# Attention units: m_sq between sine and cosine, var behind the scan, row statistics on both sides of bound; new orders at the start and end of the attention stage

## The edit

Loop: m_sq (ScalarE) goes from behind the cosine to between the two Sin; var (VectorE) from ahead of bound, in the next step, to behind the scan, in the same step as m_sq; in odd steps the first of two bn_stats goes ahead of bound, and in even steps it stays behind. End: units 61 and 63 project to the K and Q banks; the gate's key is made a step earlier and the top rounds go two a step, between var and final. Start: TensorE runs 19 matmuls on ones; fold(0) goes ahead of turn_weight(1); transposes go between the folds; ScalarE and VectorE take new orders; the first K and Q matmuls go ahead of the last transposes; setting restart and wo_g goes to step 1; copy_batch(1, 1) is issued later.

```diff
+        def out_banks(unit_step, lag):
+            return kq if unit_step is not None and unit_step >= UNITS - 4 + lag and (unit_step - lag) % 2 else pj
 # SyncE
-            for b in range(2):
-                copy_batch(b, b)
+            copy_batch(0, 0)
...
+                if s == -2:
+                    copy_batch(1, 1)
 # TensorE, projection
-                        wait(pe, final_done, 2 * u - 9 + t)
+                        if s == UNITS + 1:
+                            wait(pe, frac_done, UNITS)
+                        elif s is not None and s > UNITS + 1:
+                            wait(pe, final_done, 2 * u - 11 + t)
+                        else:
+                            wait(pe, final_done, 2 * u - 9 + t)
 # TensorE, step 0 and start
-                    pe.wait_ge(fold_done, 1)
-                    pe.wait_ge(split_done, 6)
+                    pe.wait_ge(split_done, 2)
...
+                    if s == 0:
+                        transposes(-1, 7, -1)
+                        turn_weight(3)
+                        pe.wait_ge(split_done, 6)
...
+            def warm(count):
+                for _ in range(count):
+                    pe.matmul(ps[6][:, 0:P], ones[:, :], ones[:, :], start=True, stop=True)
+            pe.wait_ge(dve_set, 1)
+            warm(13)
             pe.wait_ge(pool_set, 4)
             turn_weight(0)
+            warm(6)
+            fold(0)
             turn_weight(1)
-            fold(0)
...
+            transposes(-1, 5, -3)
             fold(1)
+            transposes(-1, 6, -2)
             turn_weight(2)
...
+            fold_bias(0)
+            fold_bias(1)
+            run_steps(pe, step, 0)
 # ScalarE
                     nc.scalar.activation(trig[:, p, 1], frac[:, p], ACT.Sin, scale=TWO_PI).then_inc(trig_done, 1)
+                    mean_square()
                     wait(act, abs_done, u + 1)
                     nc.scalar.activation(trig[:, p, 0], frac_abs[:, :, :], ACT.Sin, scale=-TWO_PI,
                                          bias=halfpi[:, 0:1]).then_inc(trig_done, 1)
-                if has(s, 4, UNITS + 4):
-                    wait(act, var_done, u - 5)
-                    wait(act, proj_mm, 2 * u - 6)
-                    nc.scalar.activation(m_sq[:, (m - 4) % 2, :], pj[:, :, D], ACT.Square, scale=1.0 / D
-                                         ).then_inc(msq_done, 1)
+                else:
+                    if s == UNITS:
+                        nc.scalar.preload_act_table_set("exp_and_others")
+                        act.wait_ge(gate_step, 1)
+                        nc.scalar.activation(gate, lg, ACT.Exp, scale=-1.0).then_inc(exp_done, 1)
+                    mean_square()
...
             turned_weight(0)
+            step(-1, 4, -4)
+            high_part(0)
             turned_weight(1)
-            high_part(0)
 # VectorE
-                if s is not None and s >= UNITS + 2:
-                    for r in range(3 * (s - UNITS - 2), 3 * (s - UNITS - 1)):
-                        top_round(r)
...
+                if s is not None and s > UNITS:
+                    variance(m - 1, u - 1)
+                    for r in range(2 * (s - UNITS - 1), 2 * (s - UNITS)):
+                        top_round(r)
+                if has_pair:
...
+                    if m % 2 == 1:
+                        row_stats(0)
                 if had_unit:
                     ...                                   # bound
+                if s is None or s >= 0:
+                    low_tokens(k, m, s)
                 if has_pair:
-                    for t in range(2):
-                        nc.vector.bn_stats(bn[:, i, t, :], x_sb[:, slot, 2 * i + t, :]).then_inc(bn_done, 1)
+                    if m % 2 == 0:
+                        row_stats(0)
+                    row_stats(1)
...                                                        # final, bn_aggr, frac, scan
+                if has(s, 4, UNITS):
+                    variance(m, u)
+                if s == UNITS:
+                        dve.wait_ge(lg_in, 32)
+                        nc.vector.scalar_tensor_tensor(out=lg, in0=lg, scalar=-87.0, in1=gate, op0=ALU.max, op1=ALU.add
+                                                       ).then_inc(gate_step, 1)
 # GpSimd: second_root() (ve2, rstd2) as before, but behind retr in steps above UNITS
```

More of the change, by code:

```diff
@@ L188, in build @@
         dve_passed, pool_passed = sem("dve_passed"), sem("pool_passed")
-        wt_mm, wt_done, vec_mm, vec_done, fold_mm, fold_done, w_hi_done, split_done = [sem(n) for n in
-            ("wt_mm", "wt_done", "vec_mm", "vec_done", "fold_mm", "fold_done",
+        wt_mm, wt_done, vec_mm, vec_done, fold_mm, bias_mm, fold_done, w_hi_done, split_done = [sem(n) for n in
+            ("wt_mm", "wt_done", "vec_mm", "vec_done", "fold_mm", "bias_mm", "fold_done",
              "w_hi_done", "split_done")]
@@ L343, in _, with transposes @@
             K_BANK, Q_BANK, V_BANK, LG_BANK = ps[0], ps[1], ps[2], ps[5]
+            def transposes(k, m, s):
+                u = 8 * k + m
+                if has(s, -3, UNITS - 3):
+                    slot, i = (m + 3) // 2 % 4, (m + 3) % 2
+                    wait(pe, xn_done, 2 * u + 8)
+                    wait(pe, lo_done, u + 3)
+                    for t in range(2):
+                        for c in range(2):
+                            mm = pe.transpose(tp_cols[:, c, :, t], xn_sb[:, slot, 2 * i + t, c * P:(c + 1) * P],
+                                              ident[:, :])
+                    mm.then_inc(tp_mm, 1)
             def step(k, m, s):
@@ L380, in step @@
                     mm.then_inc(v_mm, 1)
[L381 to L384, removed]
-                    for t in range(2):
[L386 to L389, removed]
+                transposes(k, m, s)
                 if has(s, 4, UNITS + 4):
@@ L392, in step @@
                     wait(pe, sum_done, h + 1)
+                    banks = out_banks(s, 4)
                     for t in range(2):
                         here = slice((2 * i + t) * P, (2 * i + t + 1) * P)
[L395 removed]
+                        if s == UNITS + 1:
[4 more added lines that the diff above has]
+                            wait(pe, final_done, 2 * u - 9 + t)
                         for c in range(2):
[L397 removed]
+                            pe.matmul(banks[:, t, 0:D + 1], retr[:, mh, c, here], wo_c[:, c, :],
                                       start=(c == 0), stop=(c == 1))
[L399 removed]
+                        pe.matmul(banks[:, t, D + 1:D + 2], sq_sum[:, mh, here], ones[:, 0:1], start=True, stop=True
                                   ).then_inc(proj_mm, 1)
@@ L427, in fold_output, with fold_bias @@
                 pe.matmul(ps[6][:, 0:D], ones[0:1, :], bo_row[:, :], start=False, stop=True).then_inc(fold_mm, 1)
+            def fold_bias(n):
+                for c in range(2):
+                    for a in range(2):
+                        mm = pe.matmul(ps[7][:, 384 + 2 * n + c:385 + 2 * n + c], w_tr[:, n, a, c * P:(c + 1) * P],
+                                       vec[:, n, a:a + 1], start=(a == 0), stop=(a == 1))
+                mm.then_inc(bias_mm, 1)
+            def warm(count):
[3 more added lines that the diff above has]
+            warm(13)
             pe.wait_ge(pool_set, 4)
             turn_weight(0)
+            warm(6)
+            fold(0)
             turn_weight(1)
-            fold(0)
             pe.wait_ge(vec_in, 16 * 8)
-            pe.transpose(ps[4][:, 0:16], vec_rows[:, :], ident[0:16, 0:16]).then_inc(vec_mm, 1)
+            pe.transpose(ps[5][:, 0:16], vec_rows[:, :], ident[0:16, 0:16]).then_inc(vec_mm, 1)
             pe.wait_ge(wr_in, 16)
             for c in range(2):
-                mm = pe.transpose(ps[5][:, c * E:(c + 1) * E], wr_nat[:, c * P:(c + 1) * P], ident[0:E, 0:E])
+                mm = pe.transpose(ps[5][:, 16 + c * E:16 + (c + 1) * E], wr_nat[:, c * P:(c + 1) * P], ident[0:E, 0:E])
             mm.then_inc(vec_mm, 1)
+            transposes(-1, 5, -3)
             fold(1)
+            transposes(-1, 6, -2)
             turn_weight(2)
             pe.wait_ge(vec_done, 2)
[L442 to L452, removed]
+            fold_bias(0)
+            fold_bias(1)
+            run_steps(pe, step, 0)
             pe.wait_ge(sort_step, 1)
@@ L512, in _, with high_tokens @@
         def _(act):
+            def high_tokens(k, m, s):
+                u = 8 * k + m
+                if has(s, -3, UNITS - 3):
+                    h, i = 4 * k + (m + 3) // 2, (m + 3) % 2
+                    wait(act, v_mm, 2 * h - 2)
+                    wait(act, lg_mm, h - 1)
+                    wait(act, tp_mm, u + 4)
+                    nc.scalar.activation(xn_hi_cols[:, (m + 3) // 2 % 2, :, :, 2 * i:2 * i + 2], tp_cols, ACT.Copy
+                                         ).then_inc(hi_done, 1)
             def step(k, m, s):
@@ L535, in normalize, with next_rows @@
```

(153 more changed lines are left out.)

45 lines of the change are left out of this document (24 added, 21 removed).

## The computation

```python
xn = layernorm(x)                                   # x: 16 x 1024 x 256, f32
# attention: phases, chunked cumulative sums (chunks of 64), second norm, projection
key, value, query = xn @ Wk.T + bk, xn @ Wv.T + bv, xn @ Wq.T + bq
kp = tanh(key @ Wkp.T + bkp) * phase_scale
qp = tanh(query @ Wqp.T + bqp) * phase_scale
mem_real, mem_imag = cumsum(value * cos(kp)), cumsum(value * sin(kp))
r = (mem_real * cos(qp) + mem_imag * sin(qp)) / 16
attn = xn + layernorm(r) * ln_g + ln_b @ Wo.T + bo  # the norm's result is multiplied by Wo.T
# experts: 8, each takes the 128 highest of its sigmoid(xn @ Wr.T) per batch
Xg = gather(xn, top_k(...)); Q, K, V = split(Xg @ Wqkv[e]); rope on Q, K
A = softmax(mask(Q @ K.T / sqrt(128))); ffn = scatter_add(gate * (A @ V) @ Wo[e])
out = x + attn + ffn
```

## Baseline

| | us |
|---|---|
| time, median of 3 (lowest to highest) | 1034.87 (1034.69 to 1036.31) |
| the profiled execution's own time / its span | 1036.41 / 1034.7 |
| one attention unit in the loop, from the var instructions of the timeline | 8.0 |
| busy from 200 to 300 us: PE / DVE / ACT / POOL | 93.98 / 95.85 / 91.02 / 83.16 |
| VectorE's first top round / the find (L834) begins | 545.07 / 596.41 |
| first gathered row lands at the experts | 619.3 |

### Profiler output for the unedited kernel

How to read it: one execution, slowest core, us unless ns; L and a number is a source line. 1 busy time by engine, 2 the same in 40 slices (tenths; PEclk the granted TensorE clock), 3 DMA queues, 4 the chain that set the end, 5 groups by cost and what they waited for, 6 DMA issues and landing times. The chain is left out here.

```text
span 1034.7 us, 17613 instructions
## 1 busy us (share of the span) xinstructions
PE 863.7 (83%) x4670; PEld 703.7 (68%) x4670; DVE 874.0 (84%) x2334; ACT 702.4 (68%) x1595; POOL 761.0 (74%) x748
## 2 busy tenths in 40 slices
PE   5889999999999999999974009999988888888881
PEld 4567777777777777777754008999877777777770
DVE  5699999999999999999988977999877777777771
ACT  4889999899989999999860005666655555555550
POOL 2378888888888888888773017888888888888885
PEclk8999999999999999999986558999999999999996
DMA  9567767877778777775551404555555555555564
GB/s 308 167 179 172 184 143 188 200 181 171 165 164 200 196 164 183 155 165 111 98 133 32 142 20 115 97 98 98 96 96 98 98 98 100 98 96 96 98 94 51
DMA packets 80747, 138.41 MB, mean 134 GB/s; under 512 B 23849, under 2 KB 61250, under 8 KB 80450
## 3 DMA queue, kind: packets, MB, share of 16 engines
q0 software_dynamic: 35840, 73.42, 42.7%
q1 hardware_dynamic: 43234, 62.94, 18.7%
q10 hardware_dynamic: 1632, 1.57, 0.5%
HBM read 69.75 MB, written 91.23 MB: 156 GB/s over the span
## 5 line engine op out<-in xcount | busy, mean ns | idle before, releaser
L1015 POOL DMA_INDIRECT out_x<-retr,row_ids x128 | 204.3, 1596 | 40.8 <-issue 37.5
L363 PE MATMUL kq_banks<-xn_split,w_split 128*128 128x512 f32 x768 | 195.7, 404 | 3.6 <-DVE frac L758 3.6
L1009 POOL DMA_INDIRECT wide<-xn_rows,row_ids x128 | 126.1, 985 | 77.7 <-DVE row_ids L842 38.9
L472 PE MATMUL kq_banks<-xn_split,w_split 128*128 (+1 forms) x768 | 169.0, 356 | 0.2 <-ACT sq_area L619 0.2
L363 PEld LDWEIGHTS kq_banks<-xn_split,w_split 128*128 128x128 f32 x768 | 140.5, 190 | 33.5 <-issue 4.6
L397 PE MATMUL proj_banks<-wo_c,retr 128*128 128x257 f32 x512 | 143.8, 407 | 19.7 <-DVE row_area L698 19.7
L766 DVE TENSOR_TENSOR_SCAN w_nat<-bank,wide 128x1024 f32<-128x1024 bf16 x64 | 146.0, 2282 | 0.4 <-POOL w_nat L955 0.4
L472 PEld LDWEIGHTS kq_banks<-xn_split,w_split 128*128 128x128 f32 x768 | 130.4, 192 | 0.7 <-ACT sq_area L619 0.6
L378 PE MATMUL bank<-xn_split,w_split 128*128 128x512 f32 x384 | 106.2, 412 | 28.9 <-DVE wide L728 28.9
L378 PEld LDWEIGHTS bank<-xn_split,w_split 128*128 128x128 f32 x384 | 67.2, 188 | 73.0 <-DVE wide L728 61.4
L625 ACT ACTIVATE w_split<-kq_banks 128x256 fp32r<-128x256 f32 x128 | 49.2, 384 | 93.8 <-PE kq_banks L495 93.5
(11 more groups left out here) (130 smaller groups left out, 2149.9 us busy)
## 6 DMA issues: line engine op xcount, KB each, us to landing
out_x<-row_area POOLq DMA_DIRECT2D x64, 512.0 KB, 5.8
x_sb<-in_L_attn_x SPq DMA_DIRECT2D x32, 512.0 KB, 3.7
xn_rows<-row_area SPq DMA_DIRECT2D x32, 512.0 KB, 3.4
xn_rows<-rope_rows SPq DMA_DIRECT2D x16, 384.0 KB, 10.7
row_area<-in_L_ffn_Wqkv SPq DMA_DIRECT2D x8, 384.0 KB, 6.1
wide<-xn_rows,row_ids POOLq DMA_INDIRECT x128, 3.0
out_x<-retr,row_ids POOLq DMA_INDIRECT x128, 3.9
logit_rows<-lg_sb SPq DMA_DIRECT2D x64, 16.0 KB
```

The source lines that it names most:

```text
L363: mm = pe.matmul(bank[:, :], w_split[:, n, c, wp, f * P:(f + 1) * P], part[:, j, c, :], start=(g + c == 0), stop=(g + c == 3))
L472: mm = pe.matmul(ps[1][:, 0:QW], xg_split[:, m % 2, xpart, c * P:(c + 1) * P], w_cur[:, row + c, wp, :], start=(g + c == 0), stop=(g + c = ...
L1009: nc.gpsimd.indirect_dma_start(out=xg[:, ahead % 16, :], out_offset=None, in_=xn_rows, in_offset=bass.IndirectOffsetOnAxis(ap=row_ids[:, a ...
L1015: nc.gpsimd.indirect_dma_start(out=out_rows, out_offset=bass.IndirectOffsetOnAxis(ap=row_ids[:, behind:behind + 1].bitcast(U32), axis=0), ...
```

## Expected

It took VectorE, busy 95.85 of 100 us, as the loop's fullest engine, with the wait for m_sq holding the next bound. Loop 5.6, start 5 and end 5 sum to 15.6 us: 1034.87 to 1019 us, range 1009 to 1028.

## On the chip

The kernel now needs 2.2% less time.

| | before | after |
|---|---|---|
| time, median of 4 (lowest to highest), us | 1035.13 (1034.69 to 1036.31) | 1012.19 (1011.71 to 1014.31) |
| span of the profiled execution, us | 1034.7 | 1010.4 |
| second bound starts at | 42.32 | 34.29 |
| last bound starts at | 534.96 | 516.45 |
| first top round | 545.07 | 524.88 |

The ratio is 0.9781 (95% interval 0.9764 to 0.9798), so the kernel is faster by about 22.7 us. The table splits the 24.3 us between the two spans: 8.0 us are won by the second bound, 10.5 us from there to the last bound (492.64 us before, 482.16 us after), 5.3 us from there to the find (61.45 against 56.14 us). What comes behind the find took as long as before, within 0.5 us.

What follows compares the result with a forecast made beforehand.

Steps and rivals of the forecast that it cites:

- The wait for m_sq ahead of bound holds the loop, and both it and var leave: Loop, ahead of bound: VectorE's 0.25 us idle for m_sq and then 0.16 us of var both go from there.
- Even steps gain nothing, as VectorE is their limit: Loop, even steps: bound by VectorE and no shorter than before.
- Odd steps gain 0.2 us, bound by ScalarE: Loop, odd steps: 0.37 us less behind bound, ScalarE's lg_sb copy ahead of Abs sets them, gain some 0.2 us.
- The start gives 5 us: Start: the first K matmul comes some 6 us earlier, and 5 us of it reach the loop.
- The end gives 5 us: End: top rounds cover three 1.37 us waits (4.1 us), the 1.28 us table load leaves the path; 5 us for both.
- The way to slower: m_sq delays every cosine 0.15 us (8.4 us), statistics every second bound 0.37 us (10.4 us): 1049 us; slower 0.03.

## Looking back

### Why the prediction was right in its direction, and wrong in the loop's and the start's sizes

The main cause of the measured outcome, 1035.13 to 1012.19 us, is the loop: VectorE no longer waits for m_sq ahead of bound, and one statistic in two steps fills a hole of VectorE's. With these three moves undone and everything else kept, the kernel took 1022.88 us beside a kernel before of 1035.87 us, a ratio of 0.9875 against 0.9781 with them, which is 9.7 us, and eight units took 64.03 us in place of 62.43. The start gives 8.0 us and the end 5.3 us by the positions of the same instructions in the two traces; the kernel with the loop undone has both, and took 13.0 us less than the kernel before. The forecast was 1019 us in a range of 1009 to 1028. It fell short by 4.9 us in the loop, 3.0 us in the start and 0.3 us in the end, so no error made up for another.

**The wait for m_sq ahead of bound holds the loop, and both it and var leave.** Right as to the wait; var's own 0.16 us weighed next to nothing. Before, VectorE stood 0.25 us for m_sq and then ran var ahead of each bound. With the statistics kept behind bound in every step, eight units took 63.45 us in place of 64.03, so this alone is 0.07 us a unit. Putting var alone back ahead of bound, with m_sq left between the sines, cost 0.11 us in eight units: what counted is that m_sq no longer runs behind the cosine.

**Even steps gain nothing, as VectorE is their limit.** This is the step that failed. I added 0.37 us of statistics and the whole of var to VectorE's path in even steps and called them "no shorter than before". They took 7.90 us, not 8.01. What stands for an instruction in such a path is the distance to the next start, not its duration: the statistic costs 0.34 us (198.09 to 198.43), and var, put behind the scan, costs 0.01 us, because from scan to the cosine product (turned) VectorE takes 2.38 us anyway in these steps and 2.39 us with var in between. And from the product, itself 0.69 us long, it is 0.61 us to the start of the statistic, which doesn't need it. From the product's start to bound it was 1.07 us before (208.88 to 209.95, with the wait and var in it), and is 0.61 + 0.34 = 0.95 us after; the 6.95 us from bound to the product are the same. The gain comes from the m_sq and var move alone: with both statistics behind bound even steps took 7.91 us too.

**Odd steps gain 0.2 us, bound by ScalarE.** Right in kind, too small: 7.69 us, 0.33 us less. ScalarE does hold them. Its copy of the logits runs straight into Abs (202.41 to 202.88), while frac was over at 202.72. I had charged the cosine "up to 0.15 us" for m_sq; start to start it is 0.05 us. The 0.33 us add up by the rows: frac starts 3.04 us behind bound in place of 3.39 (0.35 us less), Abs then starts 0.16 us behind the end of frac in place of 0.03 (0.13 more), m_sq costs 0.05, and from the end of the cosine to bound it is 0.14 us in place of 0.30 (0.16 less).

Together 0.1 us a unit was expected and 0.20 us came in a full turn of the loop, 0.17 us over all 62 units: 10.5 us in place of 5.6. The split of the statistics, which I had as a cost in even steps, gives as much as the m_sq and var move: with both statistics behind bound the kernel took 3.4 us more (ratio 0.9814), and eight units 63.45 us in place of 62.43; with m_sq and var put back it took 3.7 us more (ratio 0.9817), and eight units 63.10 us. The traces have the split as the larger part, the times don't tell the two apart. It fills 0.27 us in which VectorE waited for the cosine in even steps, and takes 0.34 us off its path to frac in odd ones.

**The start gives 5 us.** Too small: 8.0 us. I had K 6 us earlier and lost one of them on the way to the loop; K came 8.0 us earlier (23.70 to 15.68) and nothing was lost, as the second bound shows (42.32 to 34.29). One term that I left out is TensorE's clock. Before, it stood still around 19 us, its granted clock was 0.50, the level of 1.2 GHz, from 20 to 26 us, and the first K and Q took 4.20 us; after, the clock is 1.00, the level of 2.4 GHz, and they take 3.04 us. Without the 19 matmuls on ones K came 1.73 us later and the ratio was 0.9797 in place of 0.9781, 1.7 us, since the first fold ran at half pace. With the last transposes ahead of K again the second bound came 1.39 us later: 0.66 us stood there at the first bound, the other 0.73 came behind it, where the granted clock fell to 0.62 (24 to 28 us) and the second K and Q took 4.58 us in place of 3.04. These two figures are rough, since five kernels with the same start differ by 0.93 us in their first bound and by 0.94 us in their second. The rest, 8.0 - 1.7 - 1.4 = 4.9 us, I lay to the fold ahead of the second weight and to the other new orders of the start; no run took them one by one, so that is argued, not shown.

**The end gives 5 us.** Right in size: 5.3 us. The waits of 1.4 us ahead of three finals are gone, 4.1 us, as the final at 530.03 us shows, and the table load lies at 516.36 us, during the last units. What it gave is less plain than 1.28 us off the path. Before, a fourth such wait stood ahead of the first round, alongside the table load and the gate:

```profile
543.35 0.88 DVE L698 SCALAR_TENSOR_TENSOR row_area<-proj_banks,rstd,const_row 128x256 f32<-128x256 f32 x2 [1.40 <-POOL rstd L949]
```

After, VectorE waits 0.26 us for the logits and 0.59 us for the gate in its place. So it is four waits for two short ones. This was read from the traces; the end was not put back apart.

**The way to slower**, m_sq on every cosine and statistics on every second bound without a gain, did not come: the 0.15 us were 0.05, and the statistic fell into a hole of 0.27 us.

The Trainium skill, in "TensorE: Matmul & The Clock Gate", Part 1, has the array at half rate by default and released by activity. The trace agrees in pace: the same first fold took 3.78 us without the ones and 1.89 us behind them.

### What to carry to other kernels

Sum a saturated engine's path by start-to-start distances of the same kind of neighbours, not by durations; an instruction put where the engine waits for its own last result may cost nothing (var cost 0.01 us there in even steps). Look at even and odd steps apart when they hold different work: a statistic moved out of the odd step, which it lengthened, into the even one, where VectorE waited for the cosine, took odd steps from 7.92 to 7.69 us and left even ones at 7.90. And a small result that another engine makes behind its long instruction, though it could make it ahead of it, comes late by all of that instruction: here m_sq ended 0.94 us behind VectorE's scan when it stood behind the cosine, and with the scan or before it when it stood ahead.

### What the runs showed of the hardware

GpSimd's small ve instruction grew from 218 to 558 ns in the median, by its line's summary before and after:

```profile
L945 POOL TENSOR_SCALAR ve<-var x64: 214/218/241, 66.2 to 573.3; 128x2 f32<-128x2 f32 x64
```

```profile
L1025 POOL TENSOR_SCALAR ve<-var x64: 217/558/725, 56.8 to 543.2; 128x2 f32<-128x2 f32 x64
```

It now falls on VectorE's cosine product, and ends just behind it, as the timeline after shows:

```profile
205.35 0.69 DVE L841 TENSOR_TENSOR w_nat<-w_nat,wide 128x512 f32<-128x512 f32 x1
205.40 0.72 POOL L1025 TENSOR_SCALAR ve<-var 128x2 f32<-128x2 f32 x1 [0.24 <-DVE var L737]
```

The product ends at 206.04 and ve at 206.12. The Trainium skill says, in "SBUF — State Buffer", "SBUF: two separate sides", that a VectorE instruction with two SBUF inputs and a GpSimd instruction that reads SBUF take one port pair as an exclusive lock, and the loser fully blocks. The two rows agree with it. With var alone put back ahead of bound, ve fell clear of the product: its median was 219 ns again, and the kernel took 1012.96 us, the same as the kernel after. So the longer ve cost no time here.

The record of the granted clock says 1.00 from the first microsecond on, before and after (before, up to 18 us), yet the first fold (eight matmuls of Wkp with Wk) took 3.59 us before for what takes 1.89 us after: in the first 13 us of this program only the durations tell the pace. It also isn't the same in each execution: the 13 matmuls on ones took 4.71 to 5.91 us in the kernels that have them.

In each turn of the loop after, one even step takes 8.01 us instead of 7.90 (206.12 to 214.13). It waits for m_sq:

```profile
210.92 1.06 ACT L612 ACTIVATE wide<-frac 128x1024 f32<-128x1024 f32 x1 [0.68 <-DVE frac L756]
212.83 0.15 ACT L604 ACTIVATE m_sq<-proj_banks 128x2 f32<-128x2 f32 x1
213.02 0.16 DVE L737 SCALAR_TENSOR_TENSOR var<-proj_banks,m_sq 128x2 f32<-128x2 f32 x1
```

Abs (L612) starts 0.17 us behind the end of frac, 0.03 us in the other even steps. So m_sq ends 0.03 us behind the scan and not 0.10 us ahead of it, and from the scan to the product it is 2.51 us in place of 2.39. The kernel before has the same late Abs once a turn. Why it starts late there stays open.
